# Graph attention on eight cores: first loads in smaller pieces, in another order, on two queues

**Profile.** One profiled execution on the slowest core, in us unless ns is written; L12 is line 12 of the kernel. 1 busy time (PEld: TensorE's weight loads), 2 busy tenths in 40 slices (PEclk: granted clock), 3 DMA queues, 4 the chain that ended last, 5 costly groups with the idle time before them and its releaser, 6 DMA issues.

```text
span 222.7 us, 2660 instructions; the slowest of 8 cores (219.6 to 222.7 us)
## 1 busy us (share of the span) xinstructions
PE 208.9 (94%) x780; PEld 147.7 (66%) x780; DVE 169.3 (76%) x181; ACT 130.5 (59%) x307; POOL 178.9 (80%) x86
## 2 busy tenths in 40 slices
PE   8979969999999999999999999999999999999950
PEld 6435337586767677776768685858585858888830
DVE  0257999797888979696969696969696969980581
ACT  2253789948483939394857576665745745351370
POOL 0034799999999999999999999999999699970210
PEclk9999996999999999999999999999999999999995
DMA  5999999999999998564637996655555200000033
GB/s 131 265 360 341 348 335 336 350 297 330 331 331 330 315 284 260 184 207 134 238 107 249 262 293 184 198 179 188 190 180 201 94 0 1 3 0 0 0 102 100
DMA packets 14789, 45.86 MB, mean 206 GB/s; under 512 B 1328, under 2 KB 3888, under 8 KB 14768
## 3 DMA queue, kind: packets, MB, share of 16 engines
q1 hardware_dynamic: 14768, 45.62, 63.6%
HBM read 44.57 MB, written 1.05 MB: 205 GB/s over the span
## 4 chain that ended last, share of the span: by engine, by line
PE 80%; DMA 7%; SPq 3%; POOL 2%; issue 2%; DVE 1%; ACT 1%; ACTq 0%; DVEq 0%; POOLq 0%
PE acc L751 58%; PE acc L765 20%; DMA x_sb<-x_quads 7%; POOL x_work L299 1%; SPq L347 1%; PE sum_ps L799 1%; SPq L355 1%; POOL w_lo L414 1%; ACT res L539 1%; PE row_ps L799 1%; PE sum_ps L815 1%; SPq L373 1%; DVE res L651 0%; DVE bn L679 0%; DVE res L642 0%
## 5 line engine op out<-in xcount | busy, mean ns | idle before, releaser
L414 POOL TENSOR_TENSOR w_lo<-w,w_hi 128x1024 fp32r<-128x1024 f32 x48 | 113.6, 2402 | 3.8 <-ACT w_hi L496 3.3
L572 DVE SCALAR_TENSOR_TENSOR w<-row_ps,node_q,adj_sb 128x1024 f32<-128x1024 f32 x63 | 80.6, 1279 | 27.1 <-ACT node_v L458 15.8
L496 ACT CAST w_hi<-w 128x1024 fp32r<-128x1024 f32 x48 | 50.2, 1045 | 53.7 <-DVE w L572 53.6
L606 DVE SCALAR_TENSOR_TENSOR sum_ps<-w,node_v,sum_ps 128x1024 f32<-128x1024 f32 x63 | 80.6, 1279 | 0.2
L765 PE MATMUL acc<-w,x_whole 128*128 128x512 f32 x128 | 57.7, 593 | 1.3 <-DVE w L582 1.0
L751 PE MATMUL acc<-w_hi,x_hi 128*128 128x512 f32 x192 | 58.0, 423 | 0.0
L751 PE MATMUL acc<-w_lo,x_hi 128*128 128x512 f32 x192 | 51.8, 391 | 2.2 <-POOL w_lo L414 2.2
L751 PE MATMUL acc<-w_hi,x_lo 128*128 128x512 f32 x192 | 52.2, 393 | 0.0
L299 POOL TENSOR_TENSOR x_work<-x_sb,dst_vec 128x1024 f32<-128x1024 f32 (+1 forms) x15 | 35.3, 2356 | 17.0 <-DMA x_sb<-x_quads 17.0
L751 PEld LDWEIGHTS acc<-w_hi,x_hi 128*128 128x128 f32 x192 | 36.3, 190 | 14.0 <-issue 7.4
L751 PEld LDWEIGHTS acc<-w_lo,x_hi 128*128 128x128 f32 x192 | 36.0, 188 | 10.5 <-POOL w_lo L414 3.1
(11 more groups left out here) (55 smaller groups left out, 70.2 us busy)
## 6 DMA issues: line engine op xcount, KB each, us to landing
adj_sb<-adj SPq DMA_DIRECT2D x64, 512.0 KB, 8.9
x_sb<-x_quads SPq DMA_DIRECT2D x7, 1024.0 KB, 15.5
rows_t<-x_rows_t SPq DMA_DIRECT2D x2, 512.0 KB, 7.6
res<-x_rows SPq DMA_DIRECT2D x1, 1024.0 KB, 10.4
out<-res SPq DMA_DIRECT2D x4, 256.0 KB, 3.2
x_sb<-x_quads SPq DMA_DIRECT2D x2, 256.0 KB, 8.8
x_sb<-x_quads SPq DMA_DIRECT2D x1, 512.0 KB, 11.0
w_a<-W_a SPq DMA_DIRECT2D x1, 258.0 KB, 3.1
```

What stands on the lines that cost most here:

```text
L414: nc.gpsimd.tensor_tensor(w_lo[:, b % RING, :], w[:, b % RING, :], w_hi[:, b % RING, :].bitcast(F32), ALU.subtract).then_inc(lo_ready, 1)
L496: nc.scalar.copy(w_hi[:, b % RING, :], w[:, b % RING, :]).then_inc(hi_ready, 1)
L572: nc.vector.scalar_tensor_tensor(w[:, b % RING, :], row_ps[:, :], node_q[:, b:b + 1], adj_block(b).bitcast(U32), ALU.max, ALU.min).then_in ...
L606: made = nc.vector.scalar_tensor_tensor(sum_ps[:, :], w[:, b % RING, :], v, sum_ps[:, :], ALU.mult, ALU.add)
```

**Starting point.**

- time, median of 3 runs: 224.93 us (224.67 to 225.4)
- profiled execution: time; span of the slowest core: 224.76 us; 222.7 us
- spans of the 8 cores: 219.6 to 222.7 us
- busy: TensorE, GpSimd, VectorE, ScalarE: 208.9, 178.9, 169.3, 130.5 us
- x product of four blocks (L299), GpSimd, mean: 2.36 us
- w_lo subtraction (L414), GpSimd, mean of 48: 2.40 us
- weights (L572) and row sums (L606) of a block, VectorE, mean: 1.28 us each
- HBM read: 44.57 MB

**Task.**

```python
h = x @ W.T                       # x: 8192 x 256, W: 256 x 256, fp32
src = h @ a1
dst = h @ a2
e = leaky_relu(src[:, None] + dst[None, :], negative_slope=0.2)
e = where(adj == 0, -9e15, e)     # adj: 8192 x 8192, int32
attention = softmax(e, axis=1)
x = layernorm(x + attention @ h)  # over the 256 columns
```

**Patch.** x is loaded in a piece for blocks 8 to 11 and one for 12 to 15, where there was one for both. The second half of the rows, the second half of adjacency 0 and x of blocks 2 and 3 are issued by ScalarE, ahead of its table load; SyncE issues x of blocks 0 and 1 ahead of the first half of the rows, and then the first half of adjacency 0. Block 1 becomes whole in place of block 2. VectorE makes the x product of batch 4 (blocks 12 to 15) in place of GpSimd, and the row sums of the first blocks come later in its order.

```diff
-X_ENDS = [2, 4, 8] + list(range(16, BLOCKS + 1, 8))
-X_AFTER = {0: 1, 1: 2, 3: 3, **{8 + 4 * n: 4 + n for n in range(len(X_ENDS) - 4)}}
+X_ENDS = [2, 4, 8, 12] + list(range(16, BLOCKS + 1, 8))
+X_AFTER = {2: 2, 3: 3, 4: 4, **{8 + 4 * n: 5 + n for n in range(len(X_ENDS) - 5)}}
...
-WHOLE = (0, 2, *range(3, LAST_WHOLE + 1, 4))
+WHOLE = (0, 1, *range(3, LAST_WHOLE + 1, 4))
...
-SUMS_AT = {0: (), 1: (), 2: (0, 1), BLOCKS - 1: (BLOCKS - 2, BLOCKS - 1), **{b: (b - 1,) for b in range(3, BLOCKS - 1)}}
-VEC_DST = (0, 2)
-X_DST_AT = {2: 2}
-POOL_DST_AT = {1: 3, 3: 4, 7: 5, 11: 6}
-DOTS_AT = {0: [(1, range(2))], 1: [(2, range(2))], 2: [(2, range(2, 4))], 4: [(3, range(2))], 5: [(3, range(2, 4))],
+SUMS_AT = {0: (), 1: (), 2: (), 3: (0,), 4: (1, 2), 5: (3, 4), BLOCKS - 1: (BLOCKS - 2, BLOCKS - 1),
+           **{b: (b - 1,) for b in range(6, BLOCKS - 1)}}
+VEC_DST = (0, 2, 4)
+X_DST_AT = {2: 2, 4: 4}
+POOL_DST_AT = {2: 3, 7: 5, 11: 6}
+DOTS_AT = {0: [(1, range(2))], 2: [(2, range(4))], 4: [(3, range(2))], 5: [(3, range(2, 4))],
...
-X_HI_AT = {3: 2, 6: 3, 10: 4, 14: 5, 18: 6}
+X_HI_AT = {1: 1, 3: 2, 6: 3, 10: 4, 14: 5, 18: 6}
...
+        first_adj_loaded = sem("first_adj_loaded")
...
-            if end <= QUAD:
+            if end - first < QUAD:
...
+        def load_row_half(eng, h, loaded):
+            at = slice(h * BANK, (h + 1) * BANK)
+            eng.dma_start(rows_t[:, :, at], x_rows_t[h]).then_inc(rows_t_loaded[h], 16)
+            eng.dma_start(adj_block(0)[:, at], adj[0][:, at]).then_inc(loaded, 16)
...
         def _(sp):
             sp.dma_start(w_a[:, :, :], W_a.rearrange("(o p) k -> p o k", p=P)).then_inc(weights_loaded, 16)
-            for h in range(HALVES):
-                at = slice(h * BANK, (h + 1) * BANK)
-                sp.dma_start(rows_t[:, :, at], x_rows_t[h]
-                             ).then_inc(rows_t_loaded[h], 16)
-                if h == 0:
-                    load_x(sp, 0)
-            for b in range(ADJ_SLOTS):
+            load_x(sp, 0)
+            load_row_half(sp, 0, first_adj_loaded)
+            for b in range(1, ADJ_SLOTS):
                 load_adj(sp, b)
...
         def pool_round(pool, r):
-            pool_x_lo(pool, r, 0)
...
                 act_scale_x(act, 1, 0)
-                act_x_hi(act, 1, 0)
...
         def _(act):
+            load_row_half(act, 1, adj_loaded[0])
+            load_x(act, 1)
             nc.scalar.preload_act_table(ACT.Exp)
...
-                if h == 0:
-                    act_x_hi(act, 0, 0)
...
             wait_nodes(dve, 0)
-            wait_adj(dve, 0, 0)
             for h, made in enumerate((first_w_ready, w_ready)):
                 at = slice(h * BANK, (h + 1) * BANK)
+                dve.wait_ge(first_adj_loaded if h == 0 else adj_loaded[0], 16)
                 dve.wait_ge(row_q_ready, h + 1)
```

**Forecast.** TensorE, always busy from 32.80 us, sets the pace; only earlier idle time can be won. 2.6 us of idle, less 0.3 at the start and 0.3 left over, is 2.0 off 224.93: 222.9 us, range 220.8 to 224.8.

**After the run.** The kernel now needs 0.67% more time.

With the change the kernel takes 226.7 us (median of 4 runs, 226.32 to 227.27), before it 224.84 us in the same session: a ratio of 1.0067 (95% interval 1.0034 to 1.01). It is slower, where 222.9 us was forecast.

A forecast was written before the change was run, and what follows sets the result against it.

The forecast's parts named there:

- The start: TensorE's first block, at 14.48 us before the change, would begin 0.3 us later, within 1 us either way.
- the place behind x: At the start, x of blocks 0 and 1 precedes the rows' first half, so TensorE reads it later; no separate size.
- the shared bandwidth: At the start, the second queue takes bandwidth from the first half of the rows; no separate size.
- the halved adjacency: At the start, the first weights wait for adjacency until 13.58 us; the first adjacency load is halved; no separate size.
- The strongest way to slower: Both halves of the rows come near 12 us, first block 3 us later, about 225.8 us; slower had chance 0.11.
- TensorE's idle time between its first blocks: From 14.40 to 32.80 us, 2.62 us of TensorE idle time could be won, with 0.3 us left over.
- GpSimd's w_lo of block 4: GpSimd's first steady subtraction, at 30.38 us behind a load of x and two products, may begin near 27 us.
- this gain adds to the start: Over the whole kernel, 2.6 us of idle less 0.3 at the start and 0.3 left over gives 2.0 us.
- Handing the product of x for blocks 12 to 15 to VectorE: Takes about 2.4 us off GpSimd; on VectorE, product and postponed row sums between weights of blocks 4 to 6 cost tenths.

**Why the prediction was wrong.**

The main cause: the change puts x of blocks 0 and 1 ahead of the first half of the rows in SyncE's queue, while a second queue, ScalarE's, fetches the second half at the same time. TensorE multiplies the first half first. It got the second half at 7.2 us and the first at 12.0 us, idled for 6.07 us on the slowest core, and then ran eight products in 6.69 us that take 3.6 us when it is kept busy. The latest first block went from 14.66 to 19.17 us, the time from 224.84 to 226.7 us. Block 7 began 1.7 us later on the latest core (42.81 against 41.13 us), about what the kernel lost. With the first half of the rows ahead of x again, and nothing else undone, the kernel took 224.09 us (0.9964 of before, 0.994 to 0.9988).

**The start, forecast 0.3 us later within 1 us: this is the step that failed.** It was 4.5 us later on the latest core, 3.8 us in the mean of the eight, and later on every core than any was before (16.78 us against 14.66). The prediction saw both terms, the place behind x and the shared bandwidth, and set them off against the halved adjacency; but the adjacency was no longer what the first block waited for. By the starts of the rows' products (means of the eight cores: 8.03 us before, 9.87 us with the rows ahead of x on two queues, 12.12 us as changed) the shared bandwidth is 1.8 us and the place behind x 2.3 us. The Trainium skill's "DMA: Bandwidth & Descriptors", in its section "Queues, rings and completion order", says that each DMA engine takes turns between the queues that it has work for. The trace agrees in so far as both queues went forward side by side: by 9.5 us SyncE's had landed 258 + 256 KB and ScalarE's 512 + 256 KB, and by 12.0 us each had landed some 1,025 KB. The half of the rows that was needed second stood first in its queue, the half that was needed first stood third in the other.

**The slow matmuls behind a wait were left out of the sum.** The prediction priced a late start by the wait alone. With matmuls of no use put into the wait, rows as late cost about 1.7 us less: 225.21 us, and the products took 3.59 to 3.70 us on every core, where they had taken 5.25 to 6.69 us.

**The strongest way to slower** was named as rows near 12 us, a first block 3 us later and 225.8 us. (By the prediction's own terms, 224.93 + 3 - 2.3, it is 225.6.) It came so, by 4.5 us instead of 3, and only one half was late. Slower was given a chance of 0.11, without a size worked out for either term.

**TensorE's idle time between its first blocks, forecast as 2.3 us won (2.6 less 0.3 left over), came out in size by luck.** From the first block to block 7 the slowest core of before took 26.39 us, and the slowest after 23.84 us: 2.55 us less. But TensorE's waits in that stretch only went from 2.5 to 1.0 us, where 0.3 was to be left. About 1.4 us of the gain is slow work that fell away: before, five of the eight cores ran slow passes behind their wait (granted clock 0.61 on core 1 from 34 to 38 us), and a core that waited as long at 1.00 took 24.99 us. After, TensorE's waits had no slow passes behind them.

GpSimd's w_lo of block 4 (its subtraction for the low part of the weights), the end of the wait before, was to move from 30.38 to near 27 us. It began at 31.97 us, and with all loads in one queue and the old start at 28.33 us (slowest core). The prediction freed GpSimd but left out that w_lo also waits for w_hi, ScalarE's high part. Before the change w_hi of block 4 was cast only until 28.64 us (timeline, core 1):

```profile
27.60 1.04 ACT L496 CAST w_hi<-w 128x1024 fp32r<-128x1024 f32 x1 [1.43 <-DVE w L572]
```

In the one-queue run it was there at 27.49 us on the slowest core, and GpSimd, still in its subtraction for x, began w_lo 0.84 us behind it.

**That this gain adds to the start failed too, with one queue.** With all loads issued by SyncE in the old order and the rest of the change kept, the first block was back at 13.60 to 14.71 us on seven cores, and the time was 225.06 us, 0.9998 of before. On the slowest core TensorE waited 1.5 us for w_hi and 1.2 us for w_lo: VectorE, held up by loads, by its product of x and by the postponed row sums, began block 5's weights only at 31.95 us (28.67 us before the change, core 1). In the changed kernel the late start hid that. It need not be so with every order of the loads: with the two halves of the rows exchanged between the queues, two cores began the first block at 14.06 and 13.64 us and still reached block 7 in 23.84 and 23.72 us, while two others lost 1.5 us in the wait for w_hi. Whether all eight cores can do that, and 222.9 us be reached, stays open.

**Handing the product of x for blocks 12 to 15 to VectorE** was forecast to free 2.4 us of GpSimd for tenths on VectorE. It took 2.13 to 2.15 us there on every core, and slows the GpSimd operation beside it. With all loads in one queue and the product back on GpSimd, the kernel took 224.05 us (0.9965 of before, 0.9936 to 0.9993), not the 2 us more than 225.06 us that a plain gain would have cost. How far the best start and the best order go together stays open.

**What to carry to other kernels.**

Before splitting loads over two queues, write down in which order the consumer wants the pieces, and price each piece by all bytes ahead of it in both queues; a second queue reorders more than it speeds up (from 2 to 12 us the loads of cores 1 and 7 ran at 279 and 277 GB/s with two queues, at 250 and 248 GB/s before). A wait of TensorE can have a second price, the slow matmuls behind it: here it fell due on five of eight cores behind a wait of 1.9 us before the change, and on three of six behind one of 1.5 us that the earlier start in one queue created. Don't add two gains along one chain until the next engine's earliest time is known, its loads included.

**What the runs showed of the hardware.**

VectorE's product of x (two inputs in SBUF) and GpSimd's operations held each other up. With GpSimd idle for nearly all of its time it took 1.22 us on the same core; here it began while GpSimd was in a product, and both it and the next subtraction grew (timeline, core 7):

```profile
26.82 2.42 POOL L301 TENSOR_TENSOR x_work<-x_sb,dst_vec 128x1024 f32<-128x1024 f32 x1
26.98 1.28 DVE L573 SCALAR_TENSOR_TENSOR w<-row_ps,node_q,adj_sb 128x1024 f32<-128x1024 f32 x1
28.18 2.15 DVE L301 TENSOR_TENSOR x_work<-x_sb,dst_vec 128x1024 f32<-128x1024 f32 x1
29.31 2.69 POOL L308 TENSOR_TENSOR x_lo<-x_work,x_hi 128x768 fp32r<-128x768 f32 x1
```

GpSimd's product ends at 29.24 us and VectorE's 1.09 us behind it; GpSimd's subtraction, 1.84 us elsewhere, takes 0.85 us more. The weights, with one input in PSUM, stay at 1.28 us in the midst of GpSimd's product. The Trainium skill's "SBUF — State Buffer", in "Who interferes with whom", says that a VectorE instruction with two SBUF inputs contends with a GpSimd instruction that reads SBUF; the trace agrees, with these four rows.

The column of the granted clock doesn't show all of TensorE's slow time: on core 4 it reads 1.00 from 6.2 to 20 us after the change, and the eight products of the rows took 6.37 us there too, against 3.59 us on that core with the further matmuls in the wait.
